# Attention over a history of 200 items: two parts for the last group in place of three, and a new order of work behind the stream

**Profile.** The page is one execution under the profiler, slowest core; times in us unless marked ns, Lnnn a source line. Parts: engine busy times, 40 slices in busy tenths (PEclk is TensorE's granted clock), DMA queues, the critical chain, the costliest instruction groups (busy, mean ns, idle before and its releaser), DMA issues.

```text
span 106.4 us, 3807 instructions; the slowest of 8 cores (103.5 to 106.4 us)
## 1 busy us (share of the span) xinstructions
PE 75.9 (71%) x1535; PEld 52.8 (50%) x1535; DVE 75.6 (71%) x89; ACT 46.4 (44%) x169; POOL 26.9 (25%) x86
## 2 busy tenths in 40 slices
PE   0159451980599968947966599989929993999650
PEld 0133110460248736814854278558518853987540
DVE  3704895889867997889689748989799819128500
ACT  3240169502760385259020692552551194829310
POOL 5600899000600070034004200520330420506000
PEclk9999999588558999998599999999999999589995
DMA  1979999999999999999999999999999600000001
GB/s 10 294 200 299 331 306 321 348 350 346 330 336 350 343 330 304 367 333 357 335 311 339 334 332 347 342 326 317 335 351 342 259 4 25 6 6 0 0 0 31
DMA packets 4621, 27.13 MB, mean 255 GB/s; under 512 B 512, under 2 KB 896, under 8 KB 1920
## 3 DMA queue, kind: packets, MB, share of 16 engines
q1 hardware_dynamic: 4608, 26.95, 76.9%
HBM read 26.81 MB, written 0.13 MB: 253 GB/s over the span
## 4 chain that ended last, share of the span: by engine, by line
DMA 41%; PE 27%; DVE 12%; issue 10%; ACT 4%; SPq 2%; DVEq 0%; ACTq 0%
DMA x<-hist 41%; PE ps_scores L539 13%; PE ps_ctx L574 8%; DVE xT L292 6%; PE ps_scores L547 2%; PE ps_y L602 2%; ACT keys L449 2%; DVE weights L204 2%; DVE weights L351 1%; SPq L227 1%; PE ps_trans L595 1%; ACT outW L472 1%; PE ps_ctx L581 1%; DVE probsT L305 1%; PE ps_scores L528 1%
## 5 line engine op out<-in xcount | busy, mean ns | idle before, releaser
L292 DVE STREAM_TRANSPOSE xT<-x 128x2048 f32<-128x2048 f32 (+4 forms) x28 | 57.6, 2069 | 11.2 <-DMA x<-hist 11.1
L539 PE MATMUL ps_scores<-xT,keys 128*32 128x128 f32 (+4 forms) x544 | 29.8, 370 | 7.6 <-DVE xT L292 5.8
L204 POOL COPY weights<-probsT 32x104 f32<-32x104 f32 (+3 forms) x64 | 16.3, 255 | 62.9 <-DVE probsT L305 52.3
L539 PEld LDWEIGHTS ps_scores<-xT,keys 128*32 128x32 f32 x544 | 18.3, 125 | 18.3 <-issue 15.3
L574 PE MATMUL ps_ctx<-x,weights 128*32 128x128 f32 x768 | 25.7, 284 | 2.0 <-issue 2.0
L204 ACT COPY weights<-probsT 32x104 f32<-32x104 f32 (+3 forms) x84 | 22.0, 262 | 5.4 <-DVE probsT L305 4.5
L574 PEld LDWEIGHTS ps_ctx<-x,weights 128*32 128x32 f32 x768 | 21.5, 114 | 1.2 <-issue 0.2
L409 ACT ACTIVATE probs<-ps_scores,negmax 128x416 f32<-128x416 f32 (+3 forms) x10 | 5.4, 539 | 22.7 <-DVE negmax L296 22.7
L296 DVE TENSOR_REDUCE negmax<-ps_scores 128x1 f32<-128x417 f32 (+3 forms) x10 | 4.9, 494 | 10.4 <-PE ps_scores L547 7.2
L528 PE MATMUL ps_scores<-masked,picks 128*128 128x416 bf16 (+3 forms) x10 | 3.3, 329 | 7.8 <-issue 5.2
L429 ACT ACTIVATE ctx_rows<-ps_ctx,inverse 128x128 f32<-128x128 f32 x7 | 2.6, 368 | 13.8 <-PE ps_ctx L581 13.8
(11 more groups left out here) (59 smaller groups left out, 45.5 us busy)
## 6 DMA issues: line engine op xcount, KB each, us to landing
x<-hist SPq DMA_DIRECT2D x14, 1024.0 KB, 16.2
x<-hist SPq DMA_DIRECT2D x7, 1152.0 KB, 18.8
x<-hist SPq DMA_DIRECT2D x5, 512.0 KB, 12.7
x<-consts SPq DMA_DIRECT2D x1, 384.0 KB, 3.7
x<-hist SPq DMA_DIRECT2D x1, 384.0 KB, 14.5
x<-hist SPq DMA_DIRECT2D x1, 256.0 KB, 14.2
mask_in<-mask SPq DMA_DIRECT2D x1, 200.0 KB, 8.9
y<-y_out SPq DMA_DIRECT2D x2, 64.0 KB, 2.1
```

Source lines behind the costliest of these rows:

```text
L204: last = engine_copy(weights[g % 2][QUAD * a:QUAD * (a + 1), t0:t1, tile, a, :], probsT[g % 2][QUAD * tile:QUAD * (tile + 1), t0:t1, a, :])
L292: nc.vector.transpose(xT[g % 2][:, c0:c1], x[k][:, c0:c1]).then_inc(xT_ready, 1)
L539: last = nc.tensor.matmul(ps_scores[u % 2][QUAD * tile:QUAD * (tile + 1), first:first + (full - s0) * QUAD], keys[:, b, n0 + tile].rearran ...
```

**Old kernel.**

| what | value |
|---|---|
| median of 3 runs (lowest, highest) | 109.23 us (109.1, 111.74) |
| the profiled execution's own time | 107.95 us |
| its span, slowest core (core 7) | 106.4 us |
| spans of the 8 cores | 103.5 to 106.4 us |
| granted clock of the 8 cores | 0.894 to 0.942 |
| busy: PE, DVE, ACT, POOL | 71%, 71%, 44%, 25% |
| chain that ended last: DMA, PE, DVE, issue | 41%, 27%, 12%, 10% |
| history moved | 26.95 MB on its queue, 76.9% of 16 engines' span |

**Task.**

```python
q = target_item @ W_q.T                      # (2048, 128), 4 heads of 32
k = history_sequence @ W_k.T                 # (2048, 200, 128)
v = history_sequence @ W_v.T
scores = jnp.einsum('bhd,bhld->bhl', q, k) / SCALE      # SCALE = 32 ** 0.5
scores = jnp.where(mask[:, None, :] != 0, scores, -jnp.inf)
attn = jax.nn.softmax(scores, axis=-1)
out = jnp.einsum('bhl,bhld->bhd', attn, v)
return out.reshape(B, 128) @ W_o.T
```

**Modification.** The last group has two parts, steps 0 to 5 and 6 to 12. The second part's scores are made in two pieces (6 to 10, 11 and 12) under one maximum and one exponential. Groups 2 and 6 are loaded in four loads in place of three, and their second piece of scores begins at step 10 and not at 8. On ScalarE the weights are spread ahead of normalising and of copying ctxT. VectorE takes the last groups' work in another order. The first projection moves from before the last group's scores to the end, in two portions around the last transpose, and has a PSUM bank of its own. Joining takes two factors and one combining step in place of three and two.

```diff
-LOADS = [[(0, 4), (4, 8), (8, T)]] * 7 + [[(0, 2), (2, 4), (4, 6), (6, 8), (8, 10), (10, 11), (11, T)]]
+WHOLE_LOADS = [(0, 4), (4, 8), (8, T)]
+FINE_LOADS = [(0, 4), (4, 8), (8, 10), (10, T)]
+LOADS = [FINE_LOADS if g % LOOPED == 2 else WHOLE_LOADS for g in range(7)] + [[(0, 2), (2, 4), (4, 6), (6, 8), (8, 10), (10, 11), (11, T)]]
...
-    UNITS = [(g, 0, T) for g in range(WHOLE)] + [(LAST, 0, 6), (LAST, 6, 11), (LAST, 11, T)]
+    UNITS = [(g, 0, T) for g in range(WHOLE)] + [(LAST, 0, 6), (LAST, 6, T)]
...
     def pieces(u):
-        return [(0, 8), (8, T)] if u < WHOLE else [UNITS[u][1:]]
+        final = LOADS[u][-1][0] if u < WHOLE else None
+        return [(0, final), (final, T)] if u < WHOLE else [(0, 6)] if u == A1 else [(6, 11), (11, T)]
...
+        y_bank = [ps_y, ps_ctx[2]]
...
             transpose_rows(A1, 0)
+            take_max(WHOLE - 1)
             transpose_rows(A1, 1)
-            take_max(WHOLE - 1)
+            transpose_probs(WHOLE - 1)
             transpose_rows(A1, 2)
-            transpose_probs(WHOLE - 1)
             transpose_rows(B1, 3)
+            transpose_rows(B1, 4)
             take_max(A1)
-            transpose_rows(B1, 4)
             transpose_rows(B1, 5)
-            transpose_rows(C1, 6)
             transpose_probs(A1)
+            transpose_rows(B1, 6)
             take_max(B1)
-            take_max(C1)
             dve.wait_ge(negmax_ready, NU)
             nc.vector.tensor_reduce(group_negmax[:], negmax[:, A1:NU], AX.X, ALU.min).then_inc(group_negmax_ready, 1)
             transpose_probs(B1)
-            transpose_probs(C1)
             spread_weights(B1)
             joint_factors(0)
             joint_factors(1)
             joint_factors(2)
-            spread_weights(C1)
             joint_factors(3)
             dve.wait_ge(part_scaled, 1)
             dve.wait_ge(ctx_ready, B1 + 1)
-            nc.vector.scalar_tensor_tensor(ctx_part[:], ctx_bank(B1), factor[:, 1:2], ctx_part[:], ALU.mult,
-                                           ALU.add).then_inc(part_scaled, 1)
-            dve.wait_ge(part_scaled, 2)
-            dve.wait_ge(ctx_ready, C1 + 1)
             dve.wait_ge(ctxT_ready, LAST - 1)
-            nc.vector.scalar_tensor_tensor(ctx_rows[LAST % 2][:], ctx_bank(C1), factor[:, 2:3], ctx_part[:], ALU.mult,
+            nc.vector.scalar_tensor_tensor(ctx_rows[LAST % 2][:], ctx_bank(B1), factor[:, 1:2], ctx_part[:], ALU.mult,
                                            ALU.add).then_inc(ctx_by_dve, 1)
...
             for u in range(WHOLE):
                 exponential(u)
+                spread_weights(u)
                 if u >= 1:
                     normalize_ctx(u - 1)
                 if u >= 2:
                     copy_ctxT(u - 2)
-                spread_weights(u)
                 if u + LOOPED < GROUPS:
                     place_keys(u + LOOPED)
-            copy_y(0)
             exponential(A1)
             copy_ctxT(WHOLE - 2)
             spread_weights(A1)
             exponential(B1)
-            exponential(C1)
...
             spread_weights(B1)
             normalize_ctx(WHOLE - 1)
-            spread_weights(C1)
             copy_ctxT(WHOLE - 1)
...
             copy_ctxT(LAST)
+            copy_y(0)
             copy_y(1)
...
-            project(0)
             scores(A1, 0)
+            weighted(WHOLE - 1, 0)
             transpose_ctx(WHOLE - 2)
             scores(B1, 0)
-            weighted(WHOLE - 1, 0)
-            scores(C1, 0)
+            scores(B1, 1)
             weighted(WHOLE - 1, 1)
             weighted(A1, 0)
             transpose_ctx(WHOLE - 1)
             weighted(B1, 0)
-            weighted(C1, 0)
+            project(0, range(0, 2))
             transpose_ctx(LAST)
-            pe.wait_ge(y_copied, 1)
-            project(1)
+            project(0, range(2, H))
+            project(1, range(H))
```

More of the change, by code:

```diff
@@ L54, in target_attention @@
     LAST = GROUPS - 1
-    UNITS = [(g, 0, T) for g in range(WHOLE)] + [(LAST, 0, 6), (LAST, 6, 11), (LAST, 11, T)]
+    UNITS = [(g, 0, T) for g in range(WHOLE)] + [(LAST, 0, 6), (LAST, 6, T)]
     NU = len(UNITS)
-    A1, B1, C1 = range(NU - 3, NU)
+    A1, B1 = range(NU - 2, NU)
     def pieces(u):
-        return [(0, 8), (8, T)] if u < WHOLE else [UNITS[u][1:]]
+        final = LOADS[u][-1][0] if u < WHOLE else None
+        return [(0, final), (final, T)] if u < WHOLE else [(0, 6)] if u == A1 else [(6, 11), (11, T)]
     def halves(u):
@@ L106, in target_attention @@
         group_negmax = sb("group_negmax", [P, 1])
-        rescale = sb("rescale", [P, 3])
-        rescaled = sb("rescaled", [P, 3])
+        rescale = sb("rescale", [P, 2])
+        rescaled = sb("rescaled", [P, 2])
         group_total = sb("group_total", [P, 1])
-        factor = sb("factor", [P, 3])
+        factor = sb("factor", [P, 2])
         ctx_part = sb("ctx_part", [P, D])
@@ L365, in _ @@
                 transpose_probs(u - 1)
-                transpose_rows(u, 2)
+                for i in range(2, len(LOADS[u])):
+                    transpose_rows(u, i)
             transpose_rows(A1, 0)
+            take_max(WHOLE - 1)
             transpose_rows(A1, 1)
-            take_max(WHOLE - 1)
+            transpose_probs(WHOLE - 1)
             transpose_rows(A1, 2)
-            transpose_probs(WHOLE - 1)
             transpose_rows(B1, 3)
+            transpose_rows(B1, 4)
             take_max(A1)
-            transpose_rows(B1, 4)
             transpose_rows(B1, 5)
-            transpose_rows(C1, 6)
             transpose_probs(A1)
+            transpose_rows(B1, 6)
             take_max(B1)
-            take_max(C1)
             dve.wait_ge(negmax_ready, NU)
@@ L439, in copy_y @@
                 act.wait_ge(y_ready, n + 1)
-                nc.scalar.copy(y_out[0:rows, n], ps_y[0:rows, 0:D]).then_inc(y_copied, 1)
+                nc.scalar.copy(y_out[0:rows, n], y_bank[n][0:rows, 0:D]).then_inc(y_copied, 1)
             def place_keys(g):
@@ L595, in transpose_ctx, with project @@
                 nc.tensor.transpose(ps_trans[:, 0:P], ctx_rows[g % 2][:], ident[:]).then_inc(ctxT_ready, 1)
-            def project(n):
+            def project(n, heads):
                 g0, g1 = PROJECTED[n]
@@ L600, in project @@
                 pe.wait_ge(ctxT_copied, g1 - 1)
-                for h in range(H):
-                    last = nc.tensor.matmul(ps_y[0:rows, 0:D], ctxT[:, h, GROUP * g0:GROUP * g1], outW[:, h, :],
+                for h in heads:
+                    last = nc.tensor.matmul(y_bank[n][0:rows, 0:D], ctxT[:, h, GROUP * g0:GROUP * g1], outW[:, h, :],
                                             start=(h == 0), stop=(h == H - 1))
-                last.then_inc(y_ready, 1)
+                if h == H - 1:
+                    last.then_inc(y_ready, 1)
             pe.wait_ge(ident_ready, 1)
```

**After the run.** The kernel now needs 3.5% less time.

The changed kernel took 105.88 us (median of 4 runs, 104.52 to 106.9) against 109.16 us for the kernel before (4 runs). The ratio is 0.9649, with a 95% interval of 0.9533 to 0.9765. All ratios here are taken from the fast runs of both kernels alone, so they differ a little from the ratio of the medians.

The account below looks back on a forecast made before the run. The history stream sets the pace up to the last group; the change acts in the tail behind it. The last y copy starts near 99.2 against 103.24, 4.0 us gained: from 109.23 us to 105.3 us, range 103.9 to 107.2.

Parts of the forecast that it names:

- The wait of VectorE, 2.52 us: In the tail VectorE stands idle 2.52 us until the last group's first-part maximum; transposes were to fill this wait.
- the projection of 1.09 us on TensorE ahead of the first part's scores: TensorE does the first projection, 1.09 us, ahead of the last group's first scores, which therefore ran late.
- The third part's copies and combining step: Third part's weight copies, 1.06 us on VectorE, stand in series behind the second part's, before factors and two combining steps.
- Group 6 gains little: Group 6's larger first piece of scores waits for a transpose that the old one did not need, so little is gained.
- ScalarE's earlier copies of group 6's weights: ScalarE was to spread group 6's weights from about 83.7 instead of 85.52 us.
- The slow clock, 1.3 us under one group of 48 matmuls: Part of the second-part scores' gain: 48 matmuls took 2.86 instead of 1.52 us under the slow clock, 1.3 us.
- The walk to the end: New order walked through with old durations: second part's scores end near 90.5, last weighted sums near 96.0, last y copy starts near 99.2.
- The way to the other side: Clock falls in the denser tail over weighted sums and projections, and two stores queue: 109.6 us; slower by over 2%: 0.03.

**Why the kernel became faster, and where the prediction was right or wrong.**

**The main cause is the new order of work behind the history stream, not the two parts in place of three and hardly the moved projection; for the finer loads no gain is shown.** From the maximum over group 6's scores to the last copy to y_out, a core at full clock took 20.24 us before and 18.4 to 18.5 us after. With the new order put into the kernel before, and three parts and old loads kept, it took 18.1 us, and the time fell to 0.9765 of before. The whole change gave 0.9649 on one chip and 0.9759 on another, intervals that overlap with it. With two parts alone the ratio was 0.9984 and the stretch 20.6 us. Two moves are seen in the traces, on cores at full clock. The piece of history that had waited behind the first part's maximum is transposed ahead of it, while TensorE makes those scores (VectorE had idled 2.5 us there), so that the second part's scores start 7.32 us after the maximum of group 6 instead of 8.15. And the first half of group 6's weighted sums, 1.5 us, is done before the second part's scores, where TensorE had idled 2.06 us, and no longer between them and the last scores. Together the last scores end 9.43 us after group 6's maximum (91.22 - 81.79) instead of 11.80 (92.85 - 81.05): read from the traces, 0.83 us by the first move and some 1.5 us by the second. Of these 2.37 us, 0.55 us are given back behind the last scores, nearly all by the two parts: from the last maximum to the last y copy it took 8.25 us before, 8.30 with the order alone and 8.81 after.

**The same order brings a second gain, TensorE's clock.** Before, TensorE idled 2.06 us in front of the second part's scores, and on six of eight cores the granted clock then fell from 1.00 to 0.50, from 2.4 to 1.2 GHz, between 89.8 and 90.9 us; those cores took 21.8 instead of 20.24 us for the stretch. In none of the five profiles with the new order did a core's clock fall there. With the gap filled by matmuls of zeros in the old order no core's clock fell there either, against three of eight with the gap open on the same chip. In the two profiles with the gap open it fell behind the gap on nine of 16 cores, in the six with the gap closed, by the order or by zeros, on none of 48: the gap is the cause, though not on every core. The Trainium skill, in "TensorE: Matmul & The Clock Gate", section "HAM oscillation — how this bites in real kernels", says that waits between short bursts of matmuls put the engine back to its slow clock, so that the next burst pays. The traces agree: here a wait of 2.06 us, shorter than the waits of its example, was enough on six of eight cores. But the time is that of the slowest core, and a clock that falls earlier, in group 6's scores, costs it again: with the gap filled the ratio was 0.9969 (0.9922 to 1.0015). On that chip this is 0.3 us, while the new order alone was worth 2.6 us there (0.9765 of 110.47 us) and shortened the stretch by 2.1 us at full clock. How much of the measured time the clock is worth on the first chip is left open.

The arithmetic on core 7: 1.82 us from the shorter stretch at full clock (20.24 - 18.42), 1.56 us from the clock (21.80 - 20.24), less 0.35 us because group 6's maximum came at 81.79 instead of 81.44, makes the 3.03 us between 103.24 and 100.21. The span of core 7 fell by 4.0 us (106.4 to 102.4); the other 1.0 us lies behind the last copy, where core 7 took 3.2 us before and the other seven cores 2.1 to 2.4.

Point by point:

- **The time.** 105.3 us was forecast with a range of 103.9 to 107.2; 105.88 was measured. Faster by over 2% was right (0.9649, 0.9533 to 0.9765); on the second chip the interval of 0.9655 to 0.9863 leaves it open. That the number came so close is in part luck: of the steps named as the gain, the moved projection brought 0.35 us and the fewer parts nothing, while some 1.5 us came from weighted sums put into a wait of TensorE that the forecast did not name.
- **The wait of VectorE, 2.52 us, as what holds the tail: right in part.** It is gone, but the first part's maximum came only 0.3 us sooner (5.60 instead of 5.91 us after group 6's). The larger gain lay in TensorE's own wait behind it, 2.06 us, which the forecast did not name: group 6's weighted sums went into it. VectorE filled its own wait with transposes, as forecast, but was busy with them until the maximum: the first part's probabilities were transposed at 88.55 instead of the forecast 87.9 us (90.23 before).
- **Its reason, the projection of 1.09 us on TensorE ahead of the first part's scores: mostly wrong.** With the new order but the projection put back in front, the stretch was 18.45 us instead of 18.1, so it is worth 0.35 us. The projection (1.16 us in that trace) is hidden there, since VectorE has transposes to do meanwhile: it waited 0.48 us and not 2.5.
- **The third part's copies and combining step as something to gain: wrong.** Two parts instead of three made the stretch longer by some 0.3 us in either order (20.6 against 20.24; 18.4 against 18.1). With three parts, the last part's maximum is over 64 columns, and the second part's exponential is under way before it; TensorE starts on the last weighted sums 3.34 us after the start of the last maximum (96.68 - 93.34). With two parts it is 4.10 us (95.50 - 91.40): all 224 columns must pass the exponential, the transpose and copies of 56 columns after that maximum. The copy and combining step that are saved do not give all of this back. The time does not show the loss: with the new order and old loads, on one chip, two parts took 107.01 us and three 107.52.
- **Group 6 gains little: right, and on core 7 it gained nothing.** Its maximum came at 81.79 instead of 81.44 us. The larger first piece waits for a transpose that VectorE began only at 76.91, behind the transpose of the probabilities, and TensorE idled 2.51 us for it. I did not see that such a wait could cost the clock: on three of eight cores it was halved there, and the group's 64 tiled score matmuls took 4.35 to 5.35 instead of 2.81 us. With the old loads the clock fell on three cores of eight there too, so the finer loads are not the reason.
- **ScalarE's earlier copies of group 6's weights: size off.** They began at 84.46 instead of the forecast 83.7, and the first weighted sums of group 6 waited 0.44 us for them.
- **The slow clock, 1.3 us under one group of 48 matmuls: right, a little too small.** That group took 1.52 instead of 2.86 us, and the whole stretch lost 1.56 us on core 7 by the clock. The forecast gave no reason why the clock should hold; the reason is the closed gap.
- **The walk to the end: 1.0 us too short on core 7.** The last weighted sums ended near 97.3 instead of 96.0; 0.7 us of that was there when the last scores ended (91.22 instead of 90.5), about what group 6's weights were late, and 0.6 us is the way from there. The end went better than forecast: both projections together were out 2.9 us after the sums, against 3.2 in the forecast.
- **The way to the other side, a clock that falls in the denser tail and queueing stores: it did not come.** From 88 to 97 us the clock was 1.00 on all cores of every profile with the new order. Only with the projection put back in front did it fall, at 99.8 to 100.2 us, on three cores still ahead of their last copy, and on two of these the stretch was 18.62 and 18.73 us instead of 18.45. From the start of the last copy to the end of the span it was 2.2 to 2.4 us on all cores after, as on seven of eight before (2.1 to 2.4): the two stores did not hold each other up.

What stays open: the new order was taken as a whole, apart from the projection; the shares above are read from the traces, and no run moved one of them alone. Whether the earlier weighted sums need ScalarE's new order, and what that order is worth by itself, was not tried.

**What to carry to other kernels.**

Where an engine waits in a tail, look for work of its own that stands behind the wait and needs nothing from it, and put it in front; this was worth 1.8 us of the tail here, and taking 1.1 us of work away from in front of the wait only 0.35. Cutting a last group into fewer parts saves copies but puts a longer chain behind the last maximum, so count what follows the last piece of data and not the instructions saved (here 0.3 us longer in the stretch, though not in the measured time). Before pricing a tail, read the granted clock on every core: a gap of 2 us on TensorE can cost another 1.6 us just behind it, and closing one gap only helps the time if the slowest core has no other.

**What the runs showed of the hardware.**

- The same gap on TensorE, 2.06 us in front of the second part's scores, halves the clock on some cores and not on others: before, on six of eight, with cores 3 and 5 spared though they idled as long (2.06 us each). Once it fell, the stretch from group 6's maximum to the last y copy, 20.24 us, became 21.77 to 21.91 us.
- Eight bf16 matmuls of 128x512 zeros, 1.89 us, in a gap of 2 us left the clock at 1.00 on all eight cores behind it, and delayed the stretch by 0.1 us at most: at full clock it was 20.19 to 20.36 us against 20.24.
- A fall of the granted clock can cost about as much as the idle time that precedes it: behind an idle time of 2.75 us (core 1 after), 64 score matmuls took 5.35 us, and the group's maximum came 6.35 us after their start; behind one of 2.51 us, on core 7, which kept its clock, it was 2.81 us and 3.51 us.
